# Another order of the last product chunks and another tail in a graph convolution with attention behind it

**Trace summary.** One profiled execution on the slowest core, in us unless ns is written; L12 is line 12 of the kernel. 1 busy time (PEld: TensorE's weight loads), 2 busy tenths in 40 slices (PEclk: granted clock), 3 DMA queues, 4 the chain that ended last, 5 costly groups with the idle time before them and its releaser, 6 DMA issues.

```text
span 260.7 us, 4672 instructions; the slowest of 8 cores (253.1 to 260.7 us)
## 1 busy us (share of the span) xinstructions
PE 232.4 (89%) x1814; PEld 226.3 (87%) x1814; DVE 164.9 (63%) x288; ACT 147.8 (57%) x377; POOL 52.1 (20%) x58
## 2 busy tenths in 40 slices
PE   7799979999999999999589999797979499979980
PEld 7799979999999999999589998696978499869970
DVE  2358893636531563333448895747669988998954
ACT  2347636935698573388885459133552357957610
POOL 1048999000000000000003200003004500570011
PEclk9979999999999999999979999999999899999997
DMA  6999989999999999999999999999899627920011
GB/s 124 321 319 339 321 287 279 321 328 348 342 337 334 349 327 300 313 327 343 338 357 314 339 318 314 352 349 307 266 259 331 250 80 219 396 112 0 4 34 57
DMA packets 14054, 71.41 MB, mean 274 GB/s; under 512 B 1350, under 2 KB 4426, under 8 KB 6986
## 3 DMA queue, kind: packets, MB, share of 16 engines
q1 hardware_dynamic: 14026, 71.05, 82.7%
HBM read 70.52 MB, written 0.52 MB: 273 GB/s over the span
## 4 chain that ended last, share of the span: by engine, by line
PE 40%; DMA 25%; DVE 22%; ACT 6%; issue 3%; POOL 2%; SPq 1%; DVEq 0%; POOLq 0%; ACTq 0%
DMA raw<-in_adj_t 23%; PE ps L662 16%; PE ps L592 10%; PE ps L678 4%; ACT counted_edges L989 4%; DVE xk L1262 4%; PE ps L599 3%; DVE at L1159 3%; DVE xk L1242 2%; DMA xk<-in_x_t 2%; DVE xT_lo L1151 2%; DVE xstats L1245 2%; DVE least L1225 2%; DVE raw L1213 1%; ACT xT_hi L945 1%
## 5 line engine op out<-in xcount | busy, mean ns | idle before, releaser
L662 PE MATMUL ps<-hid,at 128*128 128x256 f32 x1024 | 126.1, 286 | 7.3 <-DVE at L1159 7.2
L662 PEld LDWEIGHTS ps<-hid,at 128*128 128x128 f32 x1024 | 124.8, 194 | 8.3 <-issue 4.2
L1159 DVE TENSOR_SCALAR at<-raw 128x2048 fp32r<-128x2048 f32 x32 | 41.8, 1307 | 44.8 <-DMA raw<-in_adj_t 26.7
L989 ACT ACTIVATE counted_edges<-at 128x512 uint8<-128x512 f32 x72 | 44.5, 621 | 19.9 <-DVE at L1159 19.2
L989 ACT ACTIVATE counted_edges<-raw 128x512 uint8<-128x512 f32 x66 | 40.8, 619 | 25.1 <-DVE raw L1213 24.9
L534 POOL TENSOR_TENSOR rstd<-xmean,consts 128x4 f32<-128x4 f32 (+1 forms) x5 | 3.7, 731 | 164.9 <-DVE xmean L1248 164.9
L497 POOL TENSOR_TENSOR hid<-hsum,hid 128x512 fp32r<-128x512 f32 x16 | 28.2, 1796 | 16.0 <-ACT hid L957 16.0
L1213 DVE TENSOR_SCALAR raw<-raw 128x2048 f32<-128x2048 f32 (+1 forms) x17 | 20.3, 1194 | 11.6 <-DMA raw<-in_adj_t 11.4
L592 PE MATMUL ps<-w_hi,xT_hi 128*128 128x256 f32 x64 | 13.9, 301 | 3.0 <-DVE xT_lo L1151 3.0
L678 PE MATMUL ps<-hid,own_at 128*128 128x256 f32 x128 | 16.0, 285 | 0.0
L678 PEld LDWEIGHTS ps<-hid,own_at 128*128 128x128 f32 x128 | 15.6, 192 | 0.1
(11 more groups left out here) (189 smaller groups left out, 309.0 us busy)
## 6 DMA issues: line engine op xcount, KB each, us to landing
raw<-in_adj_t SPq DMA_DIRECT2D x49, 1024.0 KB, 13.3
raw<-in_adj_own SPq DMA_DIRECT2D x6, 1024.0 KB, 11.5
raw<-in_adj_t SPq DMA_DIRECT2D x6, 512.0 KB, 9.3
xk<-in_x_t SPq DMA_DIRECT2D x4, 512.0 KB, 6.7
xk<-in_x SPq DMA_DIRECT2D x4, 512.0 KB, 7.2
sc<-in_adj_own SPq DMA_DIRECT2D x4, 512.0 KB, 9.5
xt_spare<-in_x_t SPq DMA_DIRECT2D x3, 512.0 KB, 14.1
xt_last<-in_x_t SPq DMA_DIRECT2D x1, 512.0 KB, 18.0
```

What stands on the lines that cost most here:

```text
L662: last = nc.tensor.matmul(ps[:, bank + t // 2, (t % 2) * F:(t % 2 + 1) * F], at[:, k % AT, q, t * P:(t + 1) * P], hid[:, GT * g + q, half ...
L989: last = nc.scalar.activation(counted_edges[:, q, :], edges[:, q, :], ACT.Copy, accum_out=degp[:, GT * g + q, r:r + 1])
L1159: ts(at[:, k % AT], raw[:, n % RAW], 0.0, None, ALU.not_equal).then_inc(at_ready, 1)
```

**Starting point.**

| what | us |
|---|---|
| median of three runs | 260.95 (258.93 to 271.49) |
| the profiled execution, its own time | 262.52 |
| its span on the slowest core (core 6) | 260.7 |
| busy in that span: PE, DVE, ACT, POOL | 232.4, 164.9, 147.8, 52.1 |
| last product chunk done, residual of block 3 begins | 195.1 |
| keys of block 3 transposed, from | 205.9 |
| first low part of the probabilities (pT_lo) | 219.9 |
| small rows turned, low part (sT_lo) | 232.6 |
| last result normalised, end | 258.1 |

**Computes.**

```python
def _L0_gnn_ref(input_features, adj, W, b):
    A = (adj != 0).astype(input_features.dtype)
    hidden = input_features @ W + b
    deg = jnp.sum(A, axis=0)
    return A @ hidden / deg[:, None]

def _L1_gnn_ref(x, b, edge_encoding, ptr, Wq, bq, Wk, bk, Wv, bv):
    graph_id = jnp.searchsorted(ptr, jnp.arange(n), side='right') - 1
    mask = graph_id[:, None] == graph_id[None, :]
    query, key, value = x @ Wq.T + bq, x @ Wk.T + bk, x @ Wv.T + bv
    a = jnp.where(mask, query @ key.T * scale, 0.0)
    scores = (a + b + edge_encoding) * jnp.where(mask, 1.0, -1000000.0)
    softmax = jax.nn.softmax(scores, axis=-1) * mask
    return softmax @ value

x = _layernorm(x + _L0_gnn_ref(x, adj, L0_gnn_W, L0_gnn_b), axis=-1)          # x (4096, 256), adj (4096, 4096)
x = _layernorm(x + _L1_gnn_ref(x, adj, adj, ...), axis=-1)
```

**Patch.** The three degree chunks of block 3 no longer alternate with its product chunks 5 to 7 but follow them, and the two first natural chunks go behind the own and degree chunks with the other four. On ScalarE the high keys of block 2 are copied ahead of the counting of those three degree chunks, and their transposes on TensorE stand before the last product chunk and not before the last but one. GpSimd makes the low keys only after block 3 is normalised and its low transposed keys are made. The exponentials inside a graph are shifted by the maximum inside alone, so they wait neither for the constants nor for the maximum outside; the two parts are joined by weights later (merge_shifts, merge_sums), and the two results are scaled by a gain each. The minima of the two first natural chunks are taken by VectorE in the middle of the weighted sum and not before the softmax. TensorE's second half of the own products takes the place of 20 filler matmuls, the small scores stand before the last weighted_keys, and the small probabilities are transposed before the values of the large rows.

```diff
@@ -61,10 +61,9 @@
     STREAM = chunk("product", 0, range(GROUPS)) + chunk("own", DG, LARGE)
     STREAM += mixed(chunk("product", 1, range(GROUPS)), degrees_of(0)) + chunk("product", 3, LARGE)
     STREAM += degrees_of(1) + chunk("product", 2, range(DG + 2)) + degrees_of(2)
-    STREAM += chunk("product", 2, range(DG + 2, GROUPS)) + mixed(chunk("product", 3, SMALL), degrees_of(3))
+    STREAM += chunk("product", 2, range(DG + 2, GROUPS)) + chunk("product", 3, SMALL) + degrees_of(3)
     NATURAL = [(0, 1), (1, 1), (2, 0), (2, 1), (3, 0), (3, 1)]
-    STREAM += chunk("own", DG, SMALL[:2]) + [("natural", i, h) for i, h in NATURAL[:QT]] + chunk("own", DG, SMALL[2:])
-    STREAM += degrees_of(DG) + [("natural", i, h) for i, h in NATURAL[QT:]]
+    STREAM += chunk("own", DG, SMALL) + degrees_of(DG) + [("natural", i, h) for i, h in NATURAL]
     INSIDE_AT = [STREAM.index(("degree", DG + 1, 2)), STREAM.index(("own", DG, DG + 1))]
     def places(*kinds):
...
@@ -434,6 +435,9 @@
                     if n in INSIDE_AT:
                         if n == INSIDE_AT[1]:
                             sp.dma_start(xk[:, DT:DT + QT, :], x[DG, :, 0:QT, :]).then_inc(late_loaded, 16)
+                            for u in range(QT):
+                                block_cols = slice(HALF + u * P, HALF + (u + 1) * P)
+                                sp.dma_start(sadj[:, u, :], adj_own[QT + u, :, block_cols]).then_inc(late_loaded, 16)
                         half = slice(INSIDE_AT.index(n) * DN // 2, (INSIDE_AT.index(n) + 1) * DN // 2)
                         sp.wait_ge(hid_done, RT)
                         for e in range(QT):
@@ -547,29 +551,43 @@
                     u, n = i - QT, STREAM.index(("natural", i, 1))
                     item = raw[:, n % RAW].rearrange("p t w -> p (t w)")
                     pool.wait_ge(*loaded(n))
-                    link(nc.gpsimd.tensor_copy(sadj[:, u, :], item[:, u * P:(u + 1) * P]))
                     for h in range(2):
                         rows = slice(h * GRAPH, (h + 1) * GRAPH)
-                        other = slice((1 - h) * GRAPH, (2 - h) * GRAPH)
-                        nc.gpsimd.memset(sadj[rows, u, other], -OUTSIDE)
                         last = nc.gpsimd.memset(item[rows, u * P + h * GRAPH:u * P + (h + 1) * GRAPH], OUTSIDE)
                     last.then_inc(masked, 1)
                     pool.wait_ge(masked, u + 1)
+
+                def mask_blocks():
+
+                    pool.wait_ge(late_loaded, 16 * (1 + QT))
+                    for u in range(QT):
+                        for h in range(2):
+                            rows = slice(h * GRAPH, (h + 1) * GRAPH)
+                            other = slice((1 - h) * GRAPH, (2 - h) * GRAPH)
+                            last = nc.gpsimd.memset(sadj[rows, u, other], -OUTSIDE)
+                    last.then_inc(sadj_masked, 1)
+
+                    pool.wait_ge(sadj_masked, 1)
                 for r in range(DG - 1):
                     power(xmean, rstd, GT * r, GT * (r + 1), var_ready, GT * (r + 1), rstd_ready)
                 power(xmean, rstd, DT - GT, DT, var_ready, DT, rstd_ready)
+                pool.wait_ge(rstd_ready, DG)
+                mask_blocks()
+                pool.wait_ge(kT_lo_ready, KT * DG)
                 keys_low(0)
                 keys_low(1)
                 power(xmean, rstd, DT, DT + QT, var_ready, DT + QT, rstd_ready)
                 keys_low(2)
                 keys_low(3)
-                mask_own(QT)
                 pool.wait_ge(sn_hi_ready, 1)
                 nc.gpsimd.tensor_tensor(sn[:, :, F:2 * F], xk[:, DT:DT + QT, :], sn[:, :, 0:F].bitcast(F32),
                                         ALU.subtract).then_inc(sn_lo_ready, 1)
+
+                pool.wait_ge(sn_lo_ready, 1)
+                mask_own(QT)
                 mask_own(QT + 1)
                 for part in range(2):
                     power(fmean, frstd, QT * part, QT * (part + 1), fvar_ready, QT * (part + 1), frstd_ready)
@@ -823,7 +841,7 @@
                     if (r, g) == (2, DG + 2):
                         keys_and_scores(0)
                         keys_and_scores(1)
-                    if (r, g) == (3, DG + 2):
+                    if (r, g) == (3, DG + 3):
                         transpose_keys(2)
                     layer0_products(k, SUMS_BANK[r], g)
                     if (r, g) == (0, GROUPS - 1):
@@ -835,12 +853,11 @@
                 own_second(DG)
                 own_second(DG + 1)
                 transpose_keys(DG - 1)
-                keep_busy(O_BANK, tT_hi[:, 0, 0:P], tT_hi[:, 0, :], 20)
+                own_second(DG + 2)
                 keys_and_scores(DG - 1)
+                own_second(DG + 3)
                 pe.wait_ge(scores, 6)
                 query_constants(CONST_BANK, 0, (kT_hi, kT_lo)).then_inc(const_ps, 1)
-                own_second(DG + 2)
-                own_second(DG + 3)
                 for i in range(PT):
                     transpose_probs(i)
                 for i in range(2 * DG):
@@ -852,12 +869,12 @@
                     if i == 5:
                         pe.wait_ge(sT_lo_ready, 1)
                         query_products(OWN_BANK, (sT_hi, sT_lo), st_ps)
-                small_scores()
+                    if i == 6:
+                        small_scores()
+                small_probs()
+                keep_busy(PT_BANK[2], tT_hi[:, 0, 0:P], tT_hi[:, 0, :], 8)
                 pe.wait_ge(u_lo_ready, 1)
                 values(O_BANK, (uT_hi, uT_lo), o_ps)
-                keep_busy(PT_BANK[2], tT_hi[:, 0, 0:P], tT_hi[:, 0, :], 36)
-                small_probs()
-                keep_busy(PT_BANK[2], tT_hi[:, 0, 0:P], tT_hi[:, 0, :], 8)
                 small_weighted()
                 keep_busy(PT_BANK[2], tT_hi[:, 0, 0:P], tT_hi[:, 0, :], 8)
                 pe.wait_ge(su_lo_ready, 1)
@@ -1030,15 +1047,16 @@
                     act.wait_ge(ready, count)
                     nc.scalar.copy(to, from_).then_inc(done, 1)
-                def small_softmax():
-                    act.wait_ge(out_step, 3)
-                    nc.scalar.activation(zweight[:], zweight[:], ACT.Exp, scale=2 * NEG).then_inc(out_weights, 1)
-                    act.wait_ge(smax_step, 4)
+                def small_exps():
+                    act.wait_ge(bias_ready, 2)
                     for u in range(QT):
                         nc.scalar.activation(sp_[:, u, :], sp_[:, u, :], ACT.Exp, scale=2.0, bias=bias[:, QT + u:QT + u + 1],
                                              accum_out=zs[:, QT + u:QT + u + 1]).then_inc(sprobs, 1)
-                    nc.scalar.activation(outw[:, QT:2 * QT], dm[:, QT:2 * QT], ACT.Exp).then_inc(sout_exp, 1)
-
+
+                def part_weights(part, cols):
+
+                    act.wait_ge(shifts_ready, part + 1)
+                    nc.scalar.activation(weight[:, :, cols], under[:, :, cols], ACT.Exp).then_inc(weights_merged, 1)
                 for n in COUNTED:
                     item = _, r, g = STREAM[n]
@@ -1057,15 +1075,11 @@
                         queries_hi(T_BANK, tT_hi, t_ps, t_hi_ready)
                     if item == ("product", 3, DG):
                         take_sums(2)
-                    if item == ("degree", DG + 2, 3):
                         keys_hi(2)
                 rows_hi(0)
+                keys_hi(DG - 1)
                 rows_hi(1)
-                keys_hi(DG - 1)
-                exp_outside(0)
-                exp_outside(1)
-
-                act.wait_ge(max_step, 4)
+                act.wait_ge(bias_ready, 1)
                 for c in range(2):
                     for e in range(QT):
                         exp_inside(c, e)
@@ -1076,21 +1090,26 @@
                     if i in (1, 2):
                         for e in range(QT):
                             exp_inside(i + 1, e)
-                    if i == 2:
-                        nc.scalar.activation(outw[:, 0:QT], dm[:, 0:QT], ACT.Exp).then_inc(out_exp, 1)
-                    if i in (3, 4):
-                        rows_hi(i - 1)
+                    if i in (2, 3):
+                        rows_hi(i)
+                    if i == 5:
+                        exp_outside(0)
                 hi(sT_hi[:], ps[:, OWN_BANK, :].rearrange("p (k w) -> p k w", k=KT), sT_ps, 1, sT_hi_ready)
                 nc.scalar.copy(sn[:, :, 0:F], xk[:, DT:DT + QT, :]).then_inc(sn_hi_ready, 1)
-                exp_outside(QT)
+                exp_outside(1)
                 queries_hi(OWN_BANK, stT_hi, st_ps, st_hi_ready)
-                exp_outside(QT + 1)
+                exp_outside(2)
+                small_exps()
                 hi(uT_hi[:], ps[:, U_BANK, :].rearrange("p (k w) -> p k w", k=KT), pu_done, 2 * DG, u_hi_ready)
-                exp_outside(QT + 2)
-                exp_outside(QT + 3)
-                small_softmax()
                 hi(spT_hi[:], ps[:, OWN_BANK, 0:QW], spT_ps, 1, spT_hi_ready)
+                exp_outside(3)
+                part_weights(0, slice(0, QT))
```

(148 more changed lines are left out.)

**After the run.** Change in run time: +4.9%.

| | before | after |
|---|---|---|
| median of the runs compared, us | 264.19 (258.93 to 271.49) | 272.52 (272.17 to 273.61) |
| ratio, 95% interval | | 1.049 (1.040 to 1.058) |
| profiled span of the slowest core, us | 260.7 | 270.9 |
| busy PE, DVE, ACT, us | 232.4, 164.9, 147.8 | 233.8, 163.8, 147.5 |
| mean granted TensorE clock of that core | 0.974 | 0.927 |

The change makes the kernel 4.9% slower: the direction of the forecast, but 1.5 us above its range. The ratio leaves disturbed runs out (of the kernel before 258.93 and 260.95 are left), so it is larger than that of the two medians. Two later sets of runs had the kernel before at 259.8 and 261.2. The engines are busy for as long as before, within 1.4 us; what is added is idle time, and a part of TensorE's work at the lower clock.

A forecast was written before the change was run, and what follows sets the result against it. From 195 us one serial chain, VectorE busy about nine tenths of it, was taken to bound the kernel, not streaming. 3.5 us gained before the first pT_lo and 8.5 lost behind gave +5, or 266.0 us, range 257.5 to 271.0.

The forecast's parts named there:

- Ahead of the probabilities: VectorE work before the first pT_lo: 4 and some 2.5 us gained, 3 us lost; pT_lo near 216.5, 3.5 us earlier.
- The normalisation of block 3: On VectorE before the first pT_lo: 5.48 us falls to about 1.4 once GpSimd waits, 4 us gained.
- The late counting: ScalarE counts three degree chunks only after block 2's high keys; block 3's residual begins near 198, not 195: 3 us lost.
- Behind the probabilities: After the first pT_lo: two more VectorE minima, a longer merge and ScalarE waits, together near 8.5 us later.
- the two minima: VectorE behind the first pT_lo: two more minima, 2.21 us and a little each, 4.8 us lost.
- waits of ScalarE: Natural chunk 1's exponential waits before the small queries: sT_lo to stT_lo lengthens from about 4.7 us to 6.5.
- the longer merge: Behind the first pT_lo: joining the two parts of the softmax adds about 1 us.
- the last natural chunk: Behind the first pT_lo: waits here and at natural chunk 0 cost about 1 us together.
- The way to the other side: Block 3's counting ends no later, late minima fill VectorE's waits: 6.5 us gained outweigh some 3 lost; ends at 257.5 us.

**Why the prediction was right in its direction and too small.**

The forecast was 266.0 us, range 257.5 to 271.0, slower by 5 us; measured were 272.5, a ratio of 1.049 (1.040 to 1.058), which is some 12.7 us. The direction was right and the mechanisms that it named were at work; the size was less than half, as it had nothing for what happens after the small rows' queries.

**The main cause.** The change moves the minima of the first two natural chunks from a place in front of the softmax, where TensorE and VectorE largely worked side by side, into the weighted sum, and ScalarE's exponentials of the same chunks in front of what the small rows wait for. With these two minima cut to 64 of 2048 columns and all else as changed, the kernel took 265.7 us instead of 272.5: 6.9 us, over half of the loss. With only the two exponentials moved behind the small queries it took 266.6 us. The two gains overlap, since both shorten the same chain: minimum, exponential, high queries, small scores.

**Ahead of the probabilities, forecast 3.5 us gained, measured 4.7 on the slowest cores.** Its parts came about. The normalisation of block 3 took 1.38 us instead of 5.48 once GpSimd no longer made low keys beside it, as said. The late counting was there too: ScalarE sat 10.9 us at TensorE's transposes, and the residual of block 3 (its sums divided by the degrees and added to the input, which needs the counts) began at 197.1 us instead of 195.1, where 3 us of delay had been forecast. With the high keys put back between the counts it began at 194.2 us and the kernel took 269.5. But the 5.48 had been read on one of only two cores with such a long normalisation; the other six had 3.5. By the medians of the eight cores the counting cost 3.0 us and the gain left over was 2.0, less than forecast.

**Behind the probabilities, forecast 8.5 us lost, measured 14.7.** This is the step that failed, and it failed in one half. Up to the small rows' queries (stT_lo done) the forecast had some 7 us, 4.8 of them for the two minima and the rest for waits of ScalarE; measured were 5.3, of which 4.2 went with the two minima cut short. Behind that point it had about 1.5 us, 1 for the longer merge of the two parts of the softmax and the rest for the last natural chunk; measured were 9.4 (29.5 us instead of 20.1). The runs showed in its place:
- TensorE's clock, which was left out: 2.9 us. TensorE waited 2.2 us for the turned small rows and 3.05 us for their queries, and its granted clock fell to the lower level, 1.2 GHz: the small scores and the last weighted product took 8.1 us (5.28 and 2.78), and 236 to 248 us averaged 0.59 of full speed, where it had been 1.00. With filler matmuls in these two waits the clock stayed at full speed there and the part behind the queries took 26.6 us (26.6 to 27.0 on the eight cores); the kernel took 270.8 us. With the two minima cut short it was 26.6 us too. The Trainium skill, "TensorE: Matmul & The Clock Gate", section "HAM oscillation — how this bites in real kernels", tells of a kernel in which waits of some 3 to 5 us for transfers, between short bursts of matmuls, put each next burst back to the lower clock; this trace shows the same behind two shorter waits, for VectorE.
- The minima of the small rows, which were taken as unmoved: 5.1 us. In the new order VectorE takes one only when the next step of the small rows is ready, having stood idle for 3.0 and 2.1 us just before. With three of them one wait earlier the part behind the queries took 24.4 us, and the kernel 268.1, 4.4 less.
- Some 1.4 us are left, near the 1 us that had been forecast for the merge; no run took the merge out.

Within the first half one more term was missed: the normalisation of the small rows took 3.90 us where it had taken 2.45, as it now starts together with GpSimd's low keys. This 1.5 us is read from the traces and was not run by itself. The half came out below its forecast all the same, so the minima and the waits together cost less there than the 7 us put down for them.

**The way to the other side did not come about.** It had assumed that the counting of block 3 would end no later and that the late minima would fall into VectorE's waits for TensorE, so that the kernel would end at 257.5 us. The residual that waits for the counts began 2.0 us later. VectorE did wait, for 2.0 and 2.8 us, but behind each late minimum, for ScalarE's exponential of the same chunk and the copy that stood behind it; with the two exponentials moved out of the way the kernel took 6.0 us less.

**Why putting the minima back does not repair it.** With their place in the stream, on VectorE and on ScalarE as before the change, the kernel took 272.4 us: from the first low part of the probabilities to the end it took 7.7 us less, but an own product that the change had put in front of the scores of block 3 then waited 4.9 us for VectorE, and the probabilities came 6.5 us later. One piece of this change could not be put back by itself without a new wait; its cost was found by making it cheap at its place.

What stays open: the parts that were run make 7.1 us for the two late minima with the clock, and 5.1 for the minima of the small rows, 12.2 of the 14.7 us lost behind the probabilities. With the 1.5 us of the normalisation it is 13.7, and the merge is not measured. The parts were run one by one; that they add up was not run.

**What to carry to other kernels.**

When work of an engine in the tail is put off, look at what the *other* engines have queued behind it in program order: here a 2.3 us minimum drew a 2.0 us exponential in front of a 0.8 us copy that TensorE was waiting for. Work that nothing waits for belongs in an engine's wait, in front of the instruction that waits, and not right behind it, when the awaited operand has come. And price every new idle time of TensorE of 2 to 3 us twice, once as a wait and once as slower matmuls behind it (here 3.0 us). A duration that one core shows should be looked up on the others before it is put in a sum: here 5.5 us stood on two cores and 3.5 on six.

**What the runs showed of the hardware.**

- With the change, two idle times of TensorE of 2.2 and 3.05 us with 3.1 us of matmuls between them were followed by some 9 us at 1.2 GHz (239 to 248). Idle times of 1.7 and 1.0 us at the same places left the clock at 2.4 GHz, in the run with two cheap minima. But idle times of 2.2 and 1.5 us, at the same places on the slowest core of the run with the high keys put back, were each followed by 1.2 GHz (231 to 234 and 238 to 244 us). So the same idle time of 2.2 us was followed by a fall in that run and not with the change, where the clock was still at 2.4 GHz until 238 us.
- VectorE's normalisation, 128x256 float32 in SBUF, takes 0.35 us a tile alone (1.38 for four) and 1.4 to 2.4 us beside a GpSimd tensor_tensor (5.48 for four, 4.84 for two in the run with the minima put early). Two conversions of 128x1024 for the own chunks took 1.29 us alone and 3.47 beside GpSimd. A minimum of 128x2048 took 2.27 to 2.29 us in either case. The Trainium skill, "SBUF — State Buffer", section "SBUF: two separate sides", states that on a port pair that GpSimd shares with some VectorE operations and not with others, whichever starts first holds it for its whole instruction while the other waits. The traces agree: only some operations are slowed, and the longest wait, 2.2 us (a conversion of 2.87 us instead of 0.68), is shorter than one GpSimd instruction, 2.4 us.
